# Convolution and experts on one core: the steps from a tile's sum to its list rows set into fewer slots, two scatters per slot

## The chip, the cores and the metric

The kernel runs on one core of a Trainium2 chip. The core has five engines that work side by side, each through its own list of instructions in order: PE (TensorE, matrix products), DVE (VectorE), ACT (ScalarE), POOL (GpSimd) and SP (SyncE, which here only issues transfers). They wait for one another through semaphores. The metric is device time of one execution in microseconds.

## What is computed

The input is x, (4, 128, 56, 56) in float32. The first half is an involution: per pixel, a 7 x 7 kernel is made from the normalised input for each of 16 channel groups and applied to the patch around the pixel.

```
x = x + conv(ln_c(x))        # h = reduce_w . ln_c(x) + b;  kern = span_w . h + b;  sum over 49 taps of kern * patch
t = to_tokens(x)             # 12544 tokens of 128 channels
t = t + ffn(ln_t(t))         # logits = t . router_w;  top 2 of 8 experts, softmax of the two
                             # y = gate * w2 . (silu(w1 . t) * (w3 . t)), summed over the two experts
```

The kernel works the experts sparsely: every token is written as a row into the lists of its two experts, and blocks of 256 rows of a list are then worked with that expert's weights.

## The kernel before

The image is cut into 28 tiles of 448 pixels (8 rows of 56). The program is written as slots, 25 to a tile. In slot u of a tile PE makes the tap kernels of two taps (`kern`, L505), DVE multiplies them with two shifted windows of the normalised input (`prod`, L749; in slot 24 a single tap, L747, here called the closing product), and the products are added up on PE by transposing matmuls into `acc_ps` (L524). Eight pairs of slots go over POOL first, which adds two products (L863, "pair sum"; issued in slots 1, 3, 6, 9, 12, 15, 18, 21).

All other work is hung into these slots by constants: a step at constant `A` runs for tile t in slot 25 t + A, so X1_AT = 28 means slot 3 of the next tile. Within a slot, every engine does its part in the order of the code: on DVE the product, then drains of the fills of the slot before, then layernorm, sum and router steps; on POOL roots, then scatters, then block adds, then the pair sum; on PE the tap kernel, then the fills, then the additions to `acc_ps`. Nothing but semaphores ties the engines' slots together.

The chain with which this document deals runs for each tile from its sum to its rows: the sum x1 (L804), the second layernorm (`ln2`: statistics L652, L657, L661 on DVE; the reciprocal root on POOL, L823; `shift_ln2`, L665, on DVE; L601 on ACT writes the rows), a transpose (fill xn2, L459), the router's logits (L463), fifteen small router steps on DVE (L679 to L735: the two best, softmax sum `gden`, `mask`, running count `incl`, `place`, `picked`, `place_i`) with the count over the tile on PE (fill rank, L468) and an exponential on ACT (L632), and last eight scatters on POOL (`hand_out`, L830), two choices by four quarters of the tile.

Expert blocks: block m starts when enough tiles are in the lists to be sure that some list holds 256 rows (`tiles_for(m)`), IN_LISTS + LOAD_AHEAD slots after that tile's start, and at least SPACING = 6 (in the tail 4) slots after the block before. SP loads rows and weights 7 slots earlier and waits for the scatters of all tiles needed. A block takes a transpose (xt, L474), three fills hid (L484 to L486) drained by ACT (silu) and DVE (L776), a fill y (L492), and two adding scatters to out on POOL (`add_block`, L842), which wait until those of the block before have landed. The 105 blocks run between the slots of the convolution, and the last of them after it, in slots from 700 on (the tail).

All fills (xt, hid, y, xn, xn2, logits, rank, h) share three PSUM buffers `tall_ps` in the order in which they are issued: a fill waits until the third last one is drained.

## Time and profile before

| | us |
|---|---|
| median of 3 runs | 1660.46 (1656.34 to 1664.01) |
| the profiled execution | 1656.13 |
| its span | 1654.3 |
| PE, DVE, POOL, ACT busy | 1312.6, 1204.0, 1079.4, 459.4 |
| pair sums on POOL, 224 | 482.8 |
| scatters to the lists on POOL, 224 | 217.0 |
| block adds on POOL, 210 | 328.5 |

The profile covers one execution. Times are counted from the start of its span. A row of a timeline gives start, duration, engine, line, operation, what is written from what, and in brackets the idle time of the engine before it and what ended it. Busy time of an engine is no bound by itself: what matters is which wait ends last in a stretch.

### The profile page before, as it was taken

How to read it: one execution, taken by the hardware profiler on the slowest of the kernel's cores; microseconds unless marked ns; L12 is line 12 of the kernel's file. 1: busy time of each engine (PE TensorE's matmuls, PEld its weight loads, DVE VectorE, ACT ScalarE, POOL GpSimd, SP SyncE). 2: the span in 40 equal slices, each digit the busy share in tenths (PEclk: the TensorE clock that was granted, in tenths of full speed). 3: DMA queues.
4: the chain of work that ended last, by engine and by line, in shares of the span. 5: the costliest groups of instructions: out<-in, count | busy, mean ns of one | idle time of the engine just before them, and what ended most of it. 6: DMA issues, size and time to landing. Idle time of an engine off the chain costs nothing.

```text
span 1654.3 us, 28398 instructions
## 1 busy us (share of the span) xinstructions
PE 1312.6 (79%) x9044; PEld 1178.1 (71%) x9044; DVE 1204.0 (73%) x2565; ACT 459.4 (28%) x1115; POOL 1079.4 (65%) x721
## 2 busy tenths in 40 slices
PE   0788878888988889888888888888888878874762
PEld 0566767777877778777787777787778767874762
DVE  3798787888878887788787887878877887731210
ACT  3111113222322233232332233322333323242321
POOL 2446667676876668766777677866777667754434
PEclk9998889999998999999999999998999999987986
DMA  6200032343423435234341443424433244456652
GB/s 200 104 12 23 23 97 70 81 101 99 128 66 86 101 97 131 47 105 102 97 127 29 122 103 101 116 39 121 100 105 90 57 114 99 120 139 178 178 143 44
DMA packets 115087, 160.94 MB, mean 97 GB/s; under 512 B 13385, under 2 KB 91787, under 8 KB 114809
## 3 DMA queue, kind: packets, MB, share of 16 engines
q1 hardware_dynamic: 77528, 132.28, 25.9%
q0 software_dynamic: 37408, 26.84, 11.5%
q8 instruction: 72, 1.18, 0.3%
q14 instruction: 79, 0.64, 0.1%
HBM read 119.97 MB, written 41.23 MB: 97 GB/s over the span
## 4 chain that ended last, share of the span: by engine, by line
PE 30%; DVE 22%; POOL 20%; issue 18%; DMA 7%; SPq 1%; ACT 0%; POOLq 0%; ACTq 0%; DVEq 0%
PE acc_ps L524 13%; DVE prod L749 10%; POOL lists L830 8%; PE kern_ps L505 8%; POOL psum L863 6%; DMA out<-y_sb,x_blk 5%; POOL out L842 5%; PE tall_ps L492 4%; DVE place L725 3%; DVE hid L776 2%; DVE stats_ln L652 1%; DVE mask L699 1%; PE tall_ps L484 1%; DVE tdiff L685 1%; PE tall_ps L485 1%
## 5 line engine op out<-in xcount | busy, mean ns | idle before, releaser
L749 DVE TENSOR_TENSOR prod<-kern_ps,xn 128x896 f32<-128x896 f32 x672 | 727.3, 1085 | 254.6 <-PE kern_ps L505 229.5
L863 POOL TENSOR_TENSOR psum<-prod 128x896 f32<-128x896 f32 x224 | 482.8, 2216 | 302.4 <-DVE prod L749 203.6
L505 PE MATMUL kern_ps<-h_stack,span 98*128 98x448 f32 x1372 | 470.6, 427 | 140.5 <-DVE prod L749 128.8
L842 POOL DMA_INDIRECT out<-y_sb,x_blk x210 | 328.5, 1564 | 162.5 <-DMA out<-y_sb,x_blk 89.2
L505 PEld LDWEIGHTS kern_ps<-h_stack,span 98*128 98x128 f32 x1372 | 223.9, 203 | 183.1 <-DVE prod L749 167.6
L524 PE MATMUL acc_ps<-ident_sb,psum 128*112 128x128 f32 x1792 | 260.6, 293 | 45.3 <-POOL psum L863 44.9
L524 PEld LDWEIGHTS acc_ps<-ident_sb,psum 128*112 128x112 f32 x1792 | 222.9, 144 | 70.5 <-POOL psum L863 63.5
L830 POOL DMA_INDIRECT lists<-row,place_i x224 | 217.0, 969 | 67.1 <-issue 58.0
L524 PE MATMUL acc_ps<-ident_sb,prod 128*112 128x128 f32 x1904 | 256.5, 277 | 0.0
L524 PEld LDWEIGHTS acc_ps<-ident_sb,prod 128*112 128x112 f32 x1904 | 222.5, 138 | 17.8 <-issue 13.7
L582 ACT ACTIVATE silu<-tall_ps 114x256 f32<-114x256 f32 x315 | 119.9, 383 | 410.1 <-PE tall_ps L486 393.0
L484 PE MATMUL tall_ps<-xf_hi,w_blk 128*114 128x256 f32 x630 | 188.7, 300 | 24.5 <-DMA w_blk<-in_w 11.1
L776 DVE TENSOR_TENSOR hid<-tall_ps,silu 114x256 f32<-114x256 f32 x315 | 130.3, 416 | 91.9 <-ACT silu L582 82.6
L492 PE MATMUL tall_ps<-w_blk,hid 114*128 114x128 f32 x1260 | 188.2, 308 | 10.6 <-DVE hid L776 9.6
L492 PEld LDWEIGHTS tall_ps<-w_blk,hid 114*128 114x128 f32 x1260 | 184.7, 223 | 15.9 <-issue 11.4
L485 PE MATMUL tall_ps<-xf_hi,w_blk 128*114 128x256 f32 x630 | 181.5, 288 | 0.0
L486 PE MATMUL tall_ps<-xf_lo,w_blk 128*114 128x256 f32 x630 | 181.2, 288 | 0.0
L586 ACT ACTIVATE y_sb<-tall_ps,x_blk 128x128 f32<-128x128 f32 x210 | 65.6, 364 | 388.8 <-PE tall_ps L492 315.9
L484 PEld LDWEIGHTS tall_ps<-xf_hi,w_blk 128*114 128x114 f32 x630 | 117.0, 186 | 36.4 <-issue 21.9
L485 PEld LDWEIGHTS tall_ps<-xf_hi,w_blk 128*114 128x114 f32 x630 | 116.8, 185 | 6.6
L486 PEld LDWEIGHTS tall_ps<-xf_lo,w_blk 128*114 128x114 f32 x630 | 115.9, 184 | 0.0
L823 POOL TENSOR_TENSOR rstd_ln<-veps_ln,minus_half 112x4 f32<-112x4 f32 x56 | 58.2, 1039 | 35.1 <-DVE veps_ln L661 34.4
(67 smaller groups left out, 1021.9 us busy)
## 6 DMA issues: line engine op xcount, KB each, us to landing
w_blk<-w_split SPq DMA_DIRECT2D x105, 684.0 KB
w_blk<-in_w SPq DMA_DIRECT2D x105, 171.0 KB
x_blk<-lists SPq DMA_DIRECT2D x105, 130.0 KB
x_tok<-in_x SPq DMA_DIRECT2D x28, 224.0 KB, 6.9
out<-x_tok SPq DMA_DIRECT2D x28, 224.0 KB
w_split<-w_blk SPq DMA_DIRECT2D x8, 684.0 KB, 3.7
lists<-row,place_i POOLq DMA_INDIRECT x224
out<-y_sb,x_blk POOLq DMA_INDIRECT x210
```

Of the source, the lines that this page charges most:

```text
L484: mm(dst, w[:, 2 * HW + a:2 * HW + a + HC], hi, start=True, stop=False)
L485: mm(dst, w[:, a:a + HC], hi, start=False, stop=False)
L486: i = mm(dst, w[:, a:a + HC], lo, start=False, stop=True)
L492: i = mm(ps[:, a * C:(a + 1) * C], hid[:, m % 2, j, a * HALF:(a + 1) * HALF], w2_blk[:, m % WRING, j * C:(j + 1) * C], start=j == 0, stop= ...
L505: last = mm(kern_ps[:, g % 2, i, 0:N], span[:, k * C:(k + 1) * C], h_stack[:, t % 2, :], start=True, stop=True)
L524: last = mm(acc_ps[0:SUB, q * C:(q + 1) * C], src[:, a * N + q * SUB:a * N + (q + 1) * SUB], ident_sb[:], is_transpose=True, start=i == 0 ...
L582: act_f(silu[:, n % SILUS, :], ps[0:HC, 0:BLK], ACT.Silu).then_inc(s_silu, 1)
L749: i = v.tensor_tensor(pair_rows(dst), kern_ps[:, g % 2, :, 0:N].rearrange("p i (r w) -> p i r w", w=W), window(start + PAIRS[u][0], PAIRS[ ...
L776: v.tensor_tensor(hid[:, t % 2, use[2], :], ps[0:HC, BLK:2 * BLK], silu[:, n % SILUS, :], ALU.mult).then_inc(free, 1)
L830: g_.indirect_dma_start(out=lists, out_offset=where, in_=row[:, t % 2, c, q, :], in_offset=None).then_inc(s_handed[t % 2], 16)
L842: g_.indirect_dma_start(out=out, out_offset=where, in_=y_sb[:, m % YRING, a, :], in_offset=None, compute_op=ALU.add, bounds_check=TOKENS + ...
L863: g_.tensor_tensor(psum2[:, k % SRING, :], prod[:, (n - 1) % PRING, :], prod[:, n % PRING, :], ALU.add).then_inc(s_sum, 1)
```

## The change

Steps of the chain are set closer: the second layernorm's statistics take two slots instead of three and its root, shift and rows follow at 2, 3 and 4 slots after its start instead of 3, 6 and 7; xn2, logits and the router follow; the twelve groups of router steps become seven (one of them empty); and POOL issues two scatters per slot over four slots instead of one over eight. The first scatter of a tile moves from slot 55 to slot 45, and IN_LISTS from 65 to 51, so that blocks start 14 slots earlier. No step is added or taken away.

```diff
-XN2_AT = LN2_AT + 9
-LOGITS_AT = XN2_AT + 2
-TOP_AT = LOGITS_AT + 2
-RANK_AT = TOP_AT + 7
+XN2_AT = LN2_AT + 6
+LOGITS_AT = XN2_AT + 1
+TOP_AT = LOGITS_AT + 1
+RANK_AT = TOP_AT + 4
 PLACE_AT = RANK_AT + 1
-HAND_AT = PLACE_AT + 5
-IN_LISTS = HAND_AT + 10
+HAND_AT = PLACE_AT + 3
+IN_LISTS = HAND_AT + 6
...
-            ROUTER_STEPS = ((0,), (1, 2), (3,), (4,), (5, 6), (7, 8), (9,), (10,), (11,), (12,), (13,), (14,))
+            ROUTER_STEPS = ((0, 1, 2), (3, 4), (5, 6, 7), (8, 9, 10), (), (11, 12), (13, 14))
...
-                if step := step_at(g, LN2_AT, LN2_AT + 6):
-                    ln("ln2", step[1], step[0])
+                if step := step_at(g, LN2_AT, LN2_AT + 3):
+                    for k in ((0, 1), (2,), (), (6,))[step[1]]:
+                        ln("ln2", k, step[0])
...
-                if step := step_at(g, LN2_AT + 3):
+                if step := step_at(g, LN2_AT + 2):
                     rsqrt("ln2", step[0])
-                if step := step_at(g, HAND_AT, HAND_AT + TOPK * SUBS - 1):
-                    hand_out(*step)
+                if step := step_at(g, HAND_AT, HAND_AT + TOPK * SUBS // 2 - 1):
+                    hand_out(step[0], 2 * step[1])
+                    hand_out(step[0], 2 * step[1] + 1)
```

On POOL, in a middle tile, this stood from pair sums 1 and 3 on (`lists<-row` is a scatter, `out<-y_sb` a block's two adds, `rstd` a root, `psum2` a pair sum):

```order
L863 TENSOR_TENSOR psum2<-prod 128x896 x2
L823 TENSOR_TENSOR rstd_ln1<-veps_ln1,minus_half 112x4
L830 DMA lists<-row,place_i 104448x130 x2
L863 TENSOR_TENSOR psum2<-prod 128x896
L823 TENSOR_TENSOR rstd_ln2<-veps_ln2,minus_half 112x4
L830 DMA lists<-row,place_i 104448x130
L842 DMA out<-y_sb,x_blk 13056x128 x2
L830 DMA lists<-row,place_i 104448x130 x2
L863 TENSOR_TENSOR psum2<-prod 128x896
L830 DMA lists<-row,place_i 104448x130 x3
L863 TENSOR_TENSOR psum2<-prod 128x896
```

And now, from pair sum 18 of a tile to pair sums 6 and 9 of the next:

```order
L865 TENSOR_TENSOR psum2<-prod 128x896
L831 DMA lists<-row,place_i 104448x130 x4
L865 TENSOR_TENSOR psum2<-prod 128x896
L831 DMA lists<-row,place_i 104448x130 x4
L843 DMA out<-y_sb,x_blk 13056x128 x2
L865 TENSOR_TENSOR psum2<-prod 128x896 x2
L824 TENSOR_TENSOR rstd_ln1<-veps_ln1,minus_half 112x4
L843 DMA out<-y_sb,x_blk 13056x128 x2
L824 TENSOR_TENSOR rstd_ln2<-veps_ln2,minus_half 112x4
L865 TENSOR_TENSOR psum2<-prod 128x896 x2
```

The scatters moved from between pair sums 3 and 12 to around pair sum 21, and a block add stands between the two roots.

On DVE, slots 5 to 10 of a middle tile before, from the second layernorm's variance (`veps_ln2`) to its shift:

```order
L661 TENSOR_SCALAR veps_ln2<-mv_ln2 112x4
L749 TENSOR_TENSOR prod<-kern_ps,xn 128x896
L776 TENSOR_TENSOR hid<-tall_ps0,silu 114x256
L749 TENSOR_TENSOR prod<-kern_ps,xn 128x896
L776 TENSOR_TENSOR hid<-tall_ps1,silu 114x256
L665 SCALAR_TENSOR_TENSOR shift_ln1<-mv_ln1,rstd_ln1 112x4
L749 TENSOR_TENSOR prod<-kern_ps,xn 128x896
L776 TENSOR_TENSOR hid<-tall_ps2,silu 114x256
L749 TENSOR_TENSOR prod<-kern_ps,xn 128x896
L769 TENSOR_TENSOR xf_lo<-tall_ps0,xf_hi 128x256
L665 SCALAR_TENSOR_TENSOR shift_ln2<-mv_ln2,rstd_ln2 112x4
```

And now, slots 5 to 8:

```order
L661 TENSOR_SCALAR veps_ln2<-mv_ln2 112x4
L749 TENSOR_TENSOR prod<-kern_ps,xn 128x896
L776 TENSOR_TENSOR hid<-tall_ps2,silu 114x256
L749 TENSOR_TENSOR prod<-kern_ps,xn 128x896
L776 TENSOR_TENSOR hid<-tall_ps0,silu 114x256
L665 SCALAR_TENSOR_TENSOR shift_ln2<-mv_ln2,rstd_ln2 112x4
L749 TENSOR_TENSOR prod<-kern_ps,xn 128x896
L665 SCALAR_TENSOR_TENSOR shift_ln1<-mv_ln1,rstd_ln1 112x4
```

The shift that needs POOL's root stood five products behind its variance, and stands two products behind it now, ahead of the first layernorm's.

On PE, slots 11 and 12 before, from a fill y to the first product of a fill hid:

```order
L492 MATMUL tall_ps1<-w2_blk,hid 128x128 x6
L455 MATMUL tall_ps2<-ident_sb,tok1 128x112 x4
L505 MATMUL kern_ps<-h_stack,span 128x448 x2
L484 MATMUL tall_ps0<-xf_hi,w_blk 114x256
L485 MATMUL tall_ps0<-xf_hi,w_blk 114x256
```

And now, from the end of a fill hid in slot 11 to the next one in slot 12:

```order
L486 MATMUL tall_ps1<-xf_lo,w_blk 114x256
L455 MATMUL tall_ps2<-ident_sb,tok1 128x112 x4
L463 MATMUL tall_ps0<-router_sb,xn2 112x8 x4
L505 MATMUL kern_ps<-h_stack,span 128x448 x2
L484 MATMUL tall_ps1<-xf_hi,w_blk 114x256
```

The fill of slot 12 took a buffer last used before slot 11; now it takes the one that the hid of slot 11 has filled.

## Rows read from the trace of the kernel before

**Rows 1.** The page, section 1: busy time, share, instructions.

```profile
PE 1312.6 (79%) x9044; PEld 1178.1 (71%) x9044; DVE 1204.0 (73%) x2565; ACT 459.4 (28%) x1115; POOL 1079.4 (65%) x721
```

**Rows 2.** Timeline of DVE: closing products of tiles 4, 26 and 27.

```profile
246.39 0.62 DVE L747 TENSOR_TENSOR prod<-kern_ps,xn 128x448 f32<-128x448 f32 x1
...
1396.92 0.61 DVE L747 TENSOR_TENSOR prod<-kern_ps,xn 128x448 f32<-128x448 f32 x1
...
1445.66 0.62 DVE L747 TENSOR_TENSOR prod<-kern_ps,xn 128x448 f32<-128x448 f32 x1
```

**Rows 3.** Timeline of DVE, tile 14: products 8, 14 and 18.

```profile
733.92 1.09 DVE L749 TENSOR_TENSOR prod<-kern_ps,xn 128x896 f32<-128x896 f32 x1 [0.57 <-PE kern_ps L505]
...
745.59 1.09 DVE L749 TENSOR_TENSOR prod<-kern_ps,xn 128x896 f32<-128x896 f32 x1 [2.20 <-PE kern_ps L505]
...
753.07 1.09 DVE L749 TENSOR_TENSOR prod<-kern_ps,xn 128x896 f32<-128x896 f32 x1 [0.38 <-PE kern_ps L505]
```

**Rows 4.** Timeline of POOL, tile 14: a pair sum, two scatters, a block's adds.

```profile
719.40 2.10 POOL L863 TENSOR_TENSOR psum<-prod 128x896 f32<-128x896 f32 x1 [6.17 <-PE acc_ps L524]
...
744.17 0.96 POOL L830 DMA_INDIRECT lists<-row,place_i  x1 [0.17 <-issue]
745.43 0.94 POOL L830 DMA_INDIRECT lists<-row,place_i  x1 [0.30 <-issue]
...
749.90 1.61 POOL L842 DMA_INDIRECT out<-y_sb,x_blk  x1 [0.17 <-issue]
751.81 1.57 POOL L842 DMA_INDIRECT out<-y_sb,x_blk  x1 [0.31 <-issue]
```

**Rows 5.** Timelines of DVE and POOL: small operations that meet a pair sum.

```profile
719.57 1.98 DVE L725 TENSOR_TENSOR place<-incl,before 112x32 f32<-112x32 f32 x1
...
217.74 0.60 DVE L665 SCALAR_TENSOR_TENSOR shift_ln<-mv_ln,rstd_ln 112x4 f32<-112x4 f32 x1
...
216.20 2.11 POOL L863 TENSOR_TENSOR psum<-prod 128x896 f32<-128x896 f32 x1
218.25 1.04 POOL L823 TENSOR_TENSOR rstd_ln<-veps_ln,minus_half 112x4 f32<-112x4 f32 x1
...
262.32 2.57 DVE L661 TENSOR_SCALAR veps_ln<-mv_ln 112x4 f32<-112x4 f32 x1
...
262.74 2.13 POOL L863 TENSOR_TENSOR psum<-prod 128x896 f32<-128x896 f32 x1
```

**Rows 6.** Groups by line, whole span: busy us, mean ns of one.

```profile
L685 DVE TENSOR_TENSOR tdiff<-top 112x32 f32<-112x32 f32 x28 | 74.8, 2671 | 0.0
...
L699 DVE TENSOR_TENSOR mask<-hot 112x32 f32<-112x32 f32 x28 | 23.7, 848 | 0.0
```

**Rows 7.** Stretches of tile 14: busy of five engines, granted clock, DMA.

```profile
725.70:729.10 3.40, 3.40 (x18) 3.40 (x17) 3.40 (x10) 0.62 (x2) 2.58 (x3) 0.50 0.31 75
...
732.00:748.00 16.00, 14.58 (x118) 13.63 (x117) 11.52 (x18) 7.87 (x21) 13.78 (x12) 1.00 0.27 69
```

**Rows 8.** Timeline of PE, tile 14: fills y, transposes, in slots 3, 4, 17, 18.

```profile
725.47 2.56 PE L492 MATMUL tall_ps<-w_blk,hid 114*128 114x128 f32 x12
727.82 1.67 PE L524 MATMUL acc_ps<-ident_sb,psum 128*112 128x128 f32 x8
...
751.12 1.50 PE L492 MATMUL tall_ps<-w_blk,hid 114*128 114x128 f32 x12
...
754.36 1.03 PE L524 MATMUL acc_ps<-ident_sb,prod 128*112 128x128 f32 x8
```

**Rows 9.** Timelines of DVE and POOL, tail: places, last scatter, block adds.

```profile
1482.96 0.21 DVE L735 TENSOR_REDUCE place_i<-picked 112x8 uint32<-112x64 f32 x1
...
1505.07 0.98 POOL L830 DMA_INDIRECT lists<-row,place_i  x1 [0.30 <-issue]
...
1523.42 1.54 POOL L842 DMA_INDIRECT out<-y_sb,x_blk  x1 [12.70 <-ACT y_sb L586]
...
1643.61 1.54 POOL L842 DMA_INDIRECT out<-y_sb,x_blk  x1 [2.46 <-DMA out<-y_sb,x_blk]
```

More of the change, by code:

```diff
@@ L625, in _ @@
                     normalise("ln1", step[0])
-                if step := step_at(g, LN2_AT + 7):
+                if step := step_at(g, LN2_AT + 4):
                     normalise("ln2", step[0])
-                if step := step_at(g, LN2_AT + 8):
+                if step := step_at(g, LN2_AT + 6):
                     second_rows(step[0])
-                if step := step_at(g, TOP_AT + 2):
+                if step := step_at(g, TOP_AT + 1):
                     act_once.wait_ge(s_rt, RT * step[0] + 3)
```

## Prediction, written before the changed kernel was run

> **What bounds the kernel now.** I read the page first, then the closing products of the tiles, then one tile slot by slot on DVE and POOL, then the tail. No engine is full, and POOL, with which the change deals most, is busy 65% of the span [rows 1]. So an average tells little, and the unit is the tile of 25 slots. Tile 4 closes (its single product, L747) at 246.39 and tile 26 at 1396.92: 22 tiles in 1150.5 us, 52.3 us each [rows 2]. After the last closing product, at 1445.66, some 208 us are left, almost 13% of the span, in which only expert blocks run. These are two places with two limits, and the change works on both.
>
> Inside a tile I split at product 8. In tile 14 it starts at 733.92 and product 18 ends at 754.16 (753.07 plus 1.09): 20.2 us [rows 3]. The other 32.1 us of a tile run from the end of product 18 to the start of product 8 of the next. Ahead of product 14 DVE waits 2.20 us for PE [rows 3]; PE in turn had waited for pair sum 9, which stood behind scatters on POOL.
>
> Two things must be seen on POOL. First, its prices: a pair sum 2.10, one scatter to the lists every 1.26, a block's two adds to out 3.48 and a gap [rows 4], a reciprocal root 1.04 [rows 5]. Second, its hold on DVE. `place` (two inputs in SBUF) starts at 719.57, 0.17 after the pair sum of 719.40, takes 1.98 us and ends with it [rows 4, 5]. An operation of DVE that meets a running pair sum waits it out. Where the order puts such operations right behind product 1, 18 or 21, on which POOL starts a pair sum, they pay.
>
> **The change part by part.**
>
> *POOL's order, in each tile.* The eight scatters leave slots 5 to 12, where one at a time stood between other work, and stand in pairs in slots 20 to 23. What they are moved past: pair sum 21, the block add of slot 24, pair sums 1 and 3, and the root of the second layernorm, which now has a block add directly ahead of it (slot 5) and pair sum 6 directly behind. From product 18 POOL has this row without a pause: pair sums 18, 21, 1, 3 and 6 (5 x 2.10 = 10.5), eight scatters with their gaps (2 x 4.9 = 9.8), two block adds with gaps (7.4), two roots (2.1): 29.8, and 0.2 of handover, so 30.0 us [rows 4, 5]. DVE, which does not pay for `tdiff` and `place` there any more, would want the second layernorm's root (`shift_ln2`, slot 7) after 32.1 less some 5.5: gone are 2.7 of `tdiff` and 0.8 of `mask` on average [rows 6], 1.9 of `place`, and, as an estimate, 2.1 for `top_at`, `scan` and eight small operations of 0.1 to 0.2; `picked`, which now stands behind product 18, pays 2 there. That is 26.5. The root ends at 28 and pair sum 6 at 30. So a wait that was nobody's, DVE on POOL's root, becomes the one that ends last, and everything queued behind it on DVE waits too: product 8, hence PE's tap kernel 10, hence the fills of xn2 and logits. The stretch of 32.1 becomes 30.0: **-2.1 us a tile.**
>
> *Slots 8 to 18.* Four terms against 20.2. PE's third use of the three tall buffers comes back one slot early: hid of slot 12 takes the buffer of hid of slot 11, which DVE empties only behind product 12. PE stands 1.7 us there (product 1.05, drain 0.4, handover): +1.7. The 2.20 wait of slot 14 goes, since no scatter delays pair sum 9, and what is late next is PE's ordinary work: -1.6. The softmax sum `gden` now stands behind product 15, on which a pair sum starts: +1.9, less 0.5 that DVE waited there before. `tdiff` falls under PE's wait of slot 12, and slots 17 and 18 lose `top` and `tdiff`: -1.0. Sum: **+0.5**.
>
> *PE's clock.* In tile 14 PE idled twice, for products 2 and 3, and the clock granted right after was 0.50 (1.2 GHz); twelve matmuls of a y fill took 2.56 against 1.50 us at full clock, eight transposes 1.67 against 1.03 [rows 7, 8]: 1.06 and 0.64, 1.7 us for one such stretch. In slots 9 to 15 it was 1.00 before [rows 7]. Now PE idles in slot 7 (3.2 us in tiles without a fourth block, 1.6 in the others) and in slot 12 (1.7): I take 1.3 stretches a tile, **+2.2**, between 0 (the old row's 1.00 stays) and 2.3 stretches, 3.9.
>
> So a tile takes 30.0 + 20.7 + 2.2 = 52.9 instead of 52.3, times 23 tiles (5 to 27): **+14 us**, with ends at -37 and +53. Tiles 0 to 4 have few or no block adds on POOL; I count them at nothing (within 3 us either way). Blocks now start 14 slots earlier and two more of them start before slot 700; since the tiles they come into are bound by POOL's row, their matmuls cost nothing there, and up to 5 us if that cover is thin. On SP the block loads move with them, and still stand three slots behind the last scatter's, so no queue is held longer.
>
> *The tail.* From the closing product to the last scatter of tile 27 it takes 59.4 us (1445.66 to 1505.07), although its places were ready at 1482.96 [rows 2, 9]: POOL had eight scatters of tile 26 and six block adds ahead. From there the blocks that need the last tile go through one by one, 18 block adds 7.07 us apart (1523.42 to 1643.61, 17 steps) [rows 9]; that part is the same afterwards. Now four scatters of tile 26 are left at the closing product (3.5 us), then the adds of slots 699, 705, 711 and 718, each waiting for the landing of the one before (7 to 8 us a step), the root between them (1.0), six scatters, an add, two scatters: 44 us. Places are ready at about 28, so they don't decide. **-15.4 us**, between -8 (the eight scatters alone) and -22 (two block adds at 7 us more, no wait for places).
>
> The sum: 14 - 15.4 = -1.5 us. The profiled execution took 1656.13 (span 1654.3 and 1.8 around it), so 1654.6; the median of the three runs, 1660.46, is 4.3 above it, and on that footing I forecast **1659 us**: no change that can be told (0.5%, 8.3 us, is about what a measurement tells).
>
> *Who gets the port.* The one place where 2 us a tile hang on a race is `shift_ln2`, released by the root that pair sum 6 follows. The rows go both ways. At 217.74 a `shift_ln` met the pair sum of 216.20, ended at 218.34 with it and so got in while the root that starts at 218.25 was coming up behind it. At 262.32 `veps_ln` began 0.42 ahead of the pair sum of 262.74 and still ended with it, after 2.57 us [rows 5]. The Trainium skill, SBUF — State Buffer, section "SBUF: two separate sides", says of the port that VectorE and GpSimd share that whichever of the two starts first gets it for the whole instruction and the other fully blocks. By that rule pair sum 6 wins here, for POOL starts its next operation within 0.1 us of the last one's end, and the time is the forecast's 1659; with the row of 217.74 it would be the first rival's. The row of 262.32 differs from the rule: the earlier starter lost.
>
> **The rivals.**
> *DVE slips in (faster).* `shift_ln2` goes between root and pair sum 6. For it the row of 217.74; against it, that operation had long been waiting, while this one is only released by the root's end. It takes 2.05 off each of 23 tiles, 47 us: 1612.
> *PE's clock and the tall buffers (slower).* The wait of slot 12 is new, stands in every tile and falls into an already thinned stretch, so the clock goes down after slot 7 and again after slot 12 in every tile, 2.3 stretches instead of my 1.3: one more of 1.7 in each of 23 tiles, 39 us, gives 1698. The kernel is slower by over 0.5% from 0.43 us a tile above my count. For it: the wait of slot 14 before was 2.20 and is replaced by one of 1.7 on PE itself; against it: tile 14's stretch ended after one y fill and eight transposes.
> *Nothing waits (faster).* POOL's idle time, 35% of the span, takes in the scatters, tiles stay at 52.3 and only the tail counts: 1645. Against it, the row of 30.0 us is longer than DVE's 26.5.
>
> **How the numbers follow.** Forecast 0.48, DVE slips in 0.20, low clock 0.22, nothing waits 0.10. The forecast's own spread (clock 0 to two stretches for part of the tiles, tail -8 to -22) is 1635 to 1683: about 0.09 of its 0.48 is under 1652, 0.26 within 0.5%, 0.13 above 1669. Faster 0.20 + 0.10 + 0.09 = 0.39; same 0.26; slower 0.22 + 0.13 = 0.35. The range reaches into both outer rivals: 1615 to 1698.
>
> **What would show it.** Tiles 5 to 27: closing products 52.9 apart; POOL without a gap from pair sum 18 to 6; DVE idle 1 to 4 us ahead of `shift_ln2`, and that operation or its wait ending with pair sum 6; PE waiting 1.7 us for `hid` in slot 12; `gden` and `picked` at 2 us, `place`, `mask` and `scan` at 0.2; clock 0.5 after slot 7. Tail: last scatter 44 us after the closing product, block adds 7 us apart as before. I am wrong if tiles differ from 52.9 by more than 1 us, if `shift_ln2` waits for nothing, or if the last scatter is not earlier.

## Result and profile after

The changed kernel takes 1718.89 us (median of 4, 1710.29 to 1723.43) against 1658.4 of the kernel before beside it: ratio 1.035, 95% interval 1.030 to 1.041. It is slower by 60 us, where 1659 was forecast and 1698 was the upper end. The profiled execution, the longest of the four, took 1723.43, its span 1721.6. Two executions among those reported below were disturbed: the profiled one of the row "and hid behind" (1718.68), so that only the times of that kernel are used, and one of 4211.91 us of the row "the same, one per slot", which the ratio leaves out.

Section 1 of the page of after, to be held against [rows 1], and the closing products of tiles 4, 26 and 27 in DVE's timeline, against [rows 2]:

```profile
PE 1336.9 (78%) x9044; PEld 1184.3 (69%) x9044; DVE 1254.7 (73%) x2565; ACT 462.2 (27%) x1117; POOL 1077.5 (63%) x721
```

```profile
253.89 0.61 DVE L747 TENSOR_TENSOR prod<-kern_ps,xn 128x448 f32<-128x448 f32 x1
...
1466.92 0.61 DVE L747 TENSOR_TENSOR prod<-kern_ps,xn 128x448 f32<-128x448 f32 x1
...
1517.80 0.62 DVE L747 TENSOR_TENSOR prod<-kern_ps,xn 128x448 f32<-128x448 f32 x1
```

Tiles 5 to 27 take 1263.9 us (1517.80 - 253.89) instead of 1199.3, 55.0 each instead of 52.1. Tiles 0 to 4 take 7.5 more, the stretch behind the last closing product 4.8 less. Nearly all of the loss is in tiles 5 to 27.

DVE's timeline of after, tile 14 (start, duration, engine, line, operation, in brackets idle time and its releaser), against [rows 3, 5]:

```profile
772.92 2.04 DVE L665 SCALAR_TENSOR_TENSOR shift_ln<-mv_ln,rstd_ln 112x4 f32<-112x4 f32 x1 [2.24 <-POOL rstd_ln L824]
774.89 1.08 DVE L749 TENSOR_TENSOR prod<-kern_ps,xn 128x896 f32<-128x896 f32 x1
...
791.08 1.95 DVE L705 SCALAR_TENSOR_TENSOR gden<-lsum,texp 112x4 f32<-112x4 f32 x1
...
795.65 0.19 DVE L725 TENSOR_TENSOR place<-incl,before 112x32 f32<-112x32 f32 x1
795.76 1.08 DVE L749 TENSOR_TENSOR prod<-kern_ps,xn 128x896 f32<-128x896 f32 x1
...
797.09 2.13 DVE L731 TENSOR_TENSOR picked<-hot,place 112x32 f32<-112x32 f32 x2
799.26 0.22 DVE L735 TENSOR_REDUCE place_i<-picked 112x8 uint32<-112x64 f32 x1
```

As predicted, DVE waits for POOL's root, `shift_ln2` then takes 2 us, `gden` and `picked` have taken over the waiting-out of pair sums, and `place`, which took 1.98, takes 0.19. POOL's timeline behind product 18 of the same tile, against [rows 4]:

```profile
796.93 2.10 POOL L865 TENSOR_TENSOR psum<-prod 128x896 f32<-128x896 f32 x1 [0.35 <-DVE prod L749]
799.76 0.99 POOL L831 DMA_INDIRECT lists<-row,place_i  x1 [0.73 <-PE acc_ps L524]
...
810.56 0.94 POOL L831 DMA_INDIRECT lists<-row,place_i  x1 [0.30 <-issue]
811.80 1.60 POOL L843 DMA_INDIRECT out<-y_sb,x_blk  x1 [0.30 <-issue]
813.71 1.56 POOL L843 DMA_INDIRECT out<-y_sb,x_blk  x1 [0.30 <-issue]
814.74 4.70 POOL L865 TENSOR_TENSOR psum<-prod 128x896 f32<-128x896 f32 x2
819.55 1.04 POOL L824 TENSOR_TENSOR rstd_ln<-veps_ln,minus_half 112x4 f32<-112x4 f32 x1
822.41 1.60 POOL L843 DMA_INDIRECT out<-y_sb,x_blk  x1 [1.82 <-DMA out<-y_sb,x_blk]
824.31 1.54 POOL L843 DMA_INDIRECT out<-y_sb,x_blk  x1 [0.30 <-issue]
825.33 1.61 POOL L824 TENSOR_TENSOR rstd_ln<-veps_ln,minus_half 112x4 f32<-112x4 f32 x1
826.36 2.62 POOL L865 TENSOR_TENSOR psum<-prod 128x896 f32<-128x896 f32 x1
```

and the shift that the last root releases, in DVE's timeline:

```profile
826.97 2.04 DVE L665 SCALAR_TENSOR_TENSOR shift_ln<-mv_ln,rstd_ln 112x4 f32<-112x4 f32 x1 [3.27 <-POOL rstd_ln L824]
```

POOL's is the row of the prediction, in its order, with two things more. The first scatter (799.76) starts 0.73 us after pair sum 18 has ended: it needs `place_i` (799.26, done 0.28 before it), which stands behind `picked`, which waited out that pair sum. (The bracket names PE; in the last tile the same 0.73 us, at 1511.35, is put down to `place_i`.) This idle time is 0.7 us in every tile. And the block add of slot 5 (822.41) waits 1.82 us until the add of slot 24 (811.80, 813.71) has landed; in tiles 5 to 27 such waits are 32.3 us, in 20 tiles. The add's rows last 1.6 us, but its landing takes longer; the list of DMA issues for those two, and for the two adds of slot 17 (793.17 and 795.02), ends with the median us from issue to landing. Of the first pair the first landed 3.8 us after its issue and the second 7.8 (third view, of the same two):

```profile
out<-y_sb,x_blk POOLq DMA_INDIRECT x2, 5.8
```

```profile
out<-y_sb,x_blk POOLq DMA_INDIRECT x2, 3.4
```

```profile
DMA to landing us min/median/max: 3.8/5.8/7.8
```

Two things stand beside the slow one. The eight scatters (799.76 to 811.50) are on the same queue directly ahead of it. And SP, which waits for the scatters of a tile before it loads blocks from the lists, starts its loads with it: in tiles 5 to 27 the first load is issued 0.2 to 0.6 us after the last scatter has landed. SP's timeline, and the stretch behind it (columns as in [rows 7], DMA share 0.92):

```profile
813.11 0.39 SPq L408 DMA_DIRECT2D x_blk<-lists  x1
813.71 0.35 SPq L415 DMA_DIRECT2D w_blk<-w_split  x1
```

```profile
814.00:822.00 8.00, 4.72 (x32) 3.66 (x32) 7.96 (x24) 0.62 (x2) 6.48 (x4) 1.00 0.92 228
```

Which of the two makes the landing late is settled under "The landing wait". The Trainium skill, Perfetto Trace Analysis, section "DMA Instruction — SWDGE (GPSIMD)", says that the end shown for a transfer issued by GpSimd is the end of writing its descriptors, not of moving the data. The rows agree: 1.6 us shown, 3.4 and 5.8 (in the median) until landing.

What waits in after, us in total, times, longest:

```profile
POOL out L843 <- DMA out<-y_sb,x_blk: 97.7, 36, 7.2
DVE shift_ln L665 <- POOL rstd_ln L824: 72.0, 25, 12.0
PE tall_ps L484 <- DVE hid L776: 33.3, 22, 1.5
```

These are sums of the whole span; the longest wait of each of the first two is in the tail. In tiles 5 to 27 the wait for the root is 58.8 us in 23 tiles, at most 3.9.

Slots 8 to 12 and 12 to 18 of tile 14 (columns as in [rows 7]), and PE in slot 10 (kernel fill, transposes of xn2, additions), against [rows 8]:

```profile
774.90:782.30 7.40, 6.18 (x36) 5.53 (x36) 4.62 (x8) 5.88 (x16) 4.67 (x4) 0.77 0.16 24
782.30:796.90 14.60, 12.25 (x92) 11.20 (x93) 13.77 (x38) 5.41 (x11) 7.88 (x5) 1.00 0.11 10
```

```profile
776.02 1.11 PE L505 MATMUL kern_ps<-h_stack,span 98*128 98x448 f32 x2 [2.72 <-DVE prod L749]
776.93 0.95 PE L459 MATMUL tall_ps<-ident_sb,row 112*128 112x112 f32 x4
777.67 1.81 PE L524 MATMUL acc_ps<-ident_sb,psum 128*112 128x128 f32 x8
```

PE idled 2.72 us while DVE waited; the eight transposing additions behind it take 1.81 instead of 1.03 [rows 8], and the granted clock of the stretch is 0.77. In the next stretch, into which PE's wait of 1.5 us in slot 12 falls, it is 1.00.

The tail on POOL, against [rows 9]:

```profile
1534.10 1.54 POOL L843 DMA_INDIRECT out<-y_sb,x_blk  x1 [7.21 <-DMA out<-y_sb,x_blk]
...
1554.43 1.53 POOL L843 DMA_INDIRECT out<-y_sb,x_blk  x1 [8.03 <-ACT y_sb L586]
...
1570.75 0.97 POOL L831 DMA_INDIRECT lists<-row,place_i  x1 [0.30 <-issue]
...
1589.88 1.55 POOL L843 DMA_INDIRECT out<-y_sb,x_blk  x1 [14.38 <-ACT y_sb L586]
...
1710.91 1.54 POOL L843 DMA_INDIRECT out<-y_sb,x_blk  x1 [2.50 <-DMA out<-y_sb,x_blk]
```

The last scatter starts 53.0 us after the closing product (59.4 before, 44 predicted); from 1589.88 the block adds go 7.12 us apart (17 steps; 7.07 before).

### The profile page after: what moved, and what is told of

It is laid out like the page before. It is cut to its first block and busy times, and to the rows that moved or that the text cites. A ratio compares the mean times of both kernels' runs of the same rounds, so it can differ in the third digit from the quotient of the medians.

```text
span 1721.6 us, 28379 instructions
## 1 busy us (share of the span) xinstructions
PE 1336.9 (78%) x9044; PEld 1184.3 (69%) x9044; DVE 1254.7 (73%) x2565; ACT 462.2 (27%) x1117; POOL 1077.5 (63%) x721
## 5 line engine op out<-in xcount | busy, mean ns | idle before, releaser
L865 POOL TENSOR_TENSOR psum<-prod 128x896 f32<-128x896 f32 x224 | 494.5, 2269 | 355.4 <-DVE prod L749 352.7
L505 PE MATMUL kern_ps<-h_stack,span 98*128 98x448 f32 x1372 | 481.3, 433 | 189.4 <-DVE prod L749 177.2
L524 PE MATMUL acc_ps<-ident_sb,psum 128*112 128x128 f32 x1792 | 257.7, 291 | 14.2 <-POOL psum L865 13.6
L524 PE MATMUL acc_ps<-ident_sb,prod 128*112 128x128 f32 x1904 | 267.1, 285 | 0.0
L524 PEld LDWEIGHTS acc_ps<-ident_sb,prod 128*112 128x112 f32 x1904 | 234.3, 140 | 24.2 <-issue 14.7
L484 PE MATMUL tall_ps<-xf_hi,w_blk 128*114 128x256 f32 x630 | 194.3, 308 | 39.9 <-DVE hid L776 33.3
L485 PE MATMUL tall_ps<-xf_hi,w_blk 128*114 128x256 f32 x630 | 186.2, 296 | 0.0
L492 PE MATMUL tall_ps<-w_blk,hid 114*128 114x128 f32 x1260 | 166.1, 284 | 6.6 <-DVE hid L776 6.6
L492 PEld LDWEIGHTS tall_ps<-w_blk,hid 114*128 114x128 f32 x1260 | 159.5, 200 | 14.0 <-issue 4.7
L484 PEld LDWEIGHTS tall_ps<-xf_hi,w_blk 128*114 128x114 f32 x630 | 122.2, 194 | 55.0 <-DVE hid L776 42.6
L485 PEld LDWEIGHTS tall_ps<-xf_hi,w_blk 128*114 128x114 f32 x630 | 121.9, 194 | 7.0
L576 ACT ACTIVATE xf_hi<-tall_ps 128x256 fp32r<-128x256 f32 x105 | 39.8, 379 | 278.3 <-PE tall_ps L474 278.3
```

The costliest lines, as they stand in the source:

```text
L484: mm(dst, w[:, 2 * HW + a:2 * HW + a + HC], hi, start=True, stop=False)
L485: mm(dst, w[:, a:a + HC], hi, start=False, stop=False)
L492: i = mm(ps[:, a * C:(a + 1) * C], hid[:, m % 2, j, a * HALF:(a + 1) * HALF], w2_blk[:, m % WRING, j * C:(j + 1) * C], start=j == 0, stop= ...
L505: last = mm(kern_ps[:, g % 2, i, 0:N], span[:, k * C:(k + 1) * C], h_stack[:, t % 2, :], start=True, stop=True)
L524: last = mm(acc_ps[0:SUB, q * C:(q + 1) * C], src[:, a * N + q * SUB:a * N + (q + 1) * SUB], ident_sb[:], is_transpose=True, start=i == 0 ...
L865: g_.tensor_tensor(psum2[:, k % SRING, :], prod[:, (n - 1) % PRING, :], prod[:, n % PRING, :], ALU.add).then_inc(s_sum, 1)
```

## Experiments

Medians, and ratios to the kernel before beside each; the rest from the profiled execution: mean us of a tile (5 to 27), of the stretch from the end of product 18 to the start of product 8, of products 9 to 12 and 13 to 18 (these three over tiles 6 on), and us from the end of the last closing product to the end.

| kernel | us | ratio, 95% | tile | 18 to 8 | 9-12 | 13-18 | tail |
|---|---|---|---|---|---|---|---|
| before | 1658.4 | | 52.1 | 32.0 | 6.0 | 13.1 | 208 |
| **after** | 1718.9 | 1.030-1.041 | 55.0 | 31.7 | 7.9 | 14.4 | 203 |
| adds one slot later | 1706.4 | 1.025-1.032 | 54.7 | 31.2 | 8.1 | 14.5 | 204 |
| hid behind tile fills | 1679.4 | 1.008-1.015 | 53.6 | 31.9 | 7.9 | 12.8 | 201 |
| both | 1704.5 | 1.018-1.029 | 54.3 | 30.8 | 9.5 | 13.3 | 200 |
| two outputs | 1613.4 | 0.963-0.975 | 52.4 | 30.5 | 6.7 | 14.2 | 147 |
| add between scatters | 1671.9 | 1.005-1.010 | 52.7 | 30.6 | 6.9 | 14.2 | 197 |
| before, two outputs | 1605.0 | 0.962-0.972 | 52.4 | 32.1 | 6.0 | 13.0 | 156 |
| chain only | 1565.2 | 0.939-0.946 | 47.7 | 25.4 | 6.9 | 14.3 | 211 |
| pairs of scatters only | 1724.7 | 1.033-1.042 | 55.3 | 30.7 | 6.0 | 17.4 | 209 |
| chain, blocks' new slots | 1714.9 | 1.030-1.036 | 53.8 | 28.7 | 8.8 | 15.6 | 220 |
| the same, adds later | 1743.2 | 1.041-1.052 | 55.2 | 26.1 | 12.2 | 16.3 | 215 |
| and hid behind | 1686.8 | 1.009-1.021 | | | | | |
| chain, scatters' new slots | 1646.7 | 0.990-0.996 | 51.4 | 30.6 | 7.3 | 12.9 | 208 |
| the same, one per slot | 1603.2 | 0.957-0.967 | 49.9 | 29.0 | 7.2 | 12.9 | 206 |
| chain only, last tile early | 1562.5 | 0.935-0.943 | 47.9 | 25.5 | 7.0 | 14.4 | 207 |

My theory after the result was that POOL's row, longer than summed by the landing wait, sets the stretch from product 18 to 8; the rival, that PE (its buffers, its clock) sets the tile and the row fills time that is there anyway.

### The row's last part: adds one slot later

```diff
-HID_AT, Y_AT, ADD_AT = (3, 4, 5), 8, 10
+HID_AT, Y_AT, ADD_AT = (3, 4, 5), 8, 11
```

> The changed kernel with ADD_AT 11 instead of 10: every block add is issued one slot later on POOL, so the one that stood in slot 5, directly ahead of the second layernorm's root, stands behind it in slot 6. Theory (POOL's row from product 18 to that root sets the tile, and the add of slot 5 with its 1.7 us wait for a landing is part of it): the root ends some 5 us earlier, shift_ln2 no longer waits (72 us in 25 tiles become under 10), and the stretch from product 18 to product 8, 31.8 us, becomes DVE's own 29.3: 23 x 2.5 = 57 off 1719, so 1662 us (1650 to 1680). Rival (the tile is set by PE, its clock and the tall buffers, and the row on POOL only fills time that is there): under 0.5 us a tile, 1708 to 1719 us.

The wait on the root goes as expected (72.0 to 4.0 us), the time does not: 0.3 us a tile in the profiled executions, 12.5 us in all by the medians, just under the rival's 1708. The edit moves every block add, and so has a second effect, which neither theory had: the add of slot 18, which stood ahead of pair sum 18, now stands behind it and ahead of the scatters. From the start of pair sum 18 to that of pair sum 1 it is 20.95 us in tile 14 (740.84 to 761.79) instead of 17.81 (796.93 to 814.74). An add is taken out of the row's end, and one is put into its front:

```profile
740.84 2.10 POOL L865 TENSOR_TENSOR psum<-prod 128x896 f32<-128x896 f32 x1 [3.92 <-DVE prod L749]
743.09 1.54 POOL L843 DMA_INDIRECT out<-y_sb,x_blk  x1 [0.16 <-issue]
```

So pair sums 1 and 3 come 3 us later, and DVE meets them. DVE and POOL in slot 4 of tile 14:

```profile
762.45 4.04 DVE L661 TENSOR_SCALAR veps_ln<-mv_ln 112x4 f32<-112x4 f32 x1
```

```profile
761.79 4.66 POOL L865 TENSOR_TENSOR psum<-prod 128x896 f32<-128x896 f32 x2
```

Pair sums 1 and 3 run back to back, as they do in after, and an operation that alone takes 0.15 to 0.25 us (as in the chain-only kernel below), and 1.4 to 1.8 in 21 tiles of after, waits both out. PE waits as well: in tiles 5 to 27 70.4 us for pair sum 1 (10.9 in after), and 21.6 for pair sum 6, ahead of which the add of slot 5 now stands. What it would give to shorten the row at its end alone, with no add behind pair sum 18, no run shows.

### PE's wait in slot 12

```diff
-    USES[_g] = [("xt", m) for m in XT_OF.get(_g, ())] + [("hid", m, j) for m, j in HID_OF.get(_g, ())]
-    USES[_g] += [("y", m) for m in Y_OF.get(_g, ())]
+    USES[_g] = [("xt", m) for m in XT_OF.get(_g, ())] + [("y", m) for m in Y_OF.get(_g, ())]
     USES[_g] += [(name, (_g - slot) // SLOTS) for name, slot in TILE_USES
                  if (_g - slot) % SLOTS == 0 and 0 <= (_g - slot) // SLOTS < TILES]
+    USES[_g] += [("hid", m, j) for m, j in HID_OF.get(_g, ())]
```

> The changed kernel with one thing in another order: in a slot the hid fills of a block go behind the tile's fills (xn, xn2, logits, rank, h) instead of ahead of them, so that the hid of slot 12 takes the tall buffer of xn and not that of the hid of slot 11. Theory (PE's wait of 1.5 us in slot 12 is the new order's, and each such wait also lowers the clock afterwards): the 33 us that PE waits for a drain of hid by DVE go to under 5, slots 9 to 12 go from 7.9 to 6.5 us, 1.4 to 2.2 us in each of 22 tiles: 1671 to 1690 us. Rival (another wait, pair sum 9 or the logits drain, is next and as late): 1708 us or more.

As the theory had it in total: no wait for a drain of hid is left at L484, a tile is 1.4 us shorter, 40 us in all by the medians (33 by the profiled executions). Not where it had it: products 9 to 12 stay at 7.9, products 13 to 18 give 1.6. And not with its second half: behind this wait the clock of after was 1.00 in tile 14 (the row from 782.30), so it lowered no clock there. So the price of this wait (+1.7 in the prediction) was about right.

> The changed kernel with both: ADD_AT 11 (alone 1706 us) and the hid fills behind the tile's fills (alone 1679 us). Theory (both take time out of stretches that follow each other, so they add up): 52.5 to 53.2 us a tile, 1662 to 1675 us. Rival (one lets the other's gain through, since with POOL's row ahead of the root shorter PE reaches slots 8 to 12 in time): under 1650 us. Other rival (POOL's row sets the whole tile, so only one counts): 1676 us or more.

Together they give less than the second alone (1704.5 against 1679.4). That is in the range of the other rival, but not by its reason, since the second alone gives 40 us: with the adds moved, `veps` and PE wait again as above (slot 4 takes 6.1 us in both kernels that have it, 3.6 in after).

### The landing wait

To take away what the add of slot 5 waits for, odd blocks add to a second copy of the output (the output then lacks their part), and each tile's sum is stored to both:

```diff
+        out2 = nc.dram_tensor("out2", (TOKENS + PADROWS, C), F32).ap()
...
-                pool_once.wait_ge(s_added, 32 * m)
+                pool_once.wait_ge(s_added[m % 2], 32 * (m // 2))
...
-                    g_.indirect_dma_start(out=out, out_offset=where, in_=y_sb[:, m % YRING, a, :], in_offset=None,
+                    g_.indirect_dma_start(out=(out, out2)[m % 2], out_offset=where, in_=y_sb[:, m % YRING, a, :], in_offset=None,
```

> The changed kernel with two copies of the output in DRAM: even blocks add to the one, odd blocks to the other (so the output lacks the odd blocks' part), each tile's sum is stored to both, and a block add waits for the landing of the block before the last only. That takes away what the add of slot 5 waits for behind the eight scatters of the queue (1.7 us in 13 of 20 tiles, 0.8 in 7) and the wait between the block adds of the tail. Theory (this wait is a part of POOL's row, which is as long as the tile's stretch from product 18 to product 8): 1.0 to 1.5 us less in each of 23 tiles, 23 to 35 us, tiles 5 to 27 together 1230 to 1240 us instead of 1264, and 20 to 60 us less tail, 1625 to 1675 us in all. Rival (the wait overlaps with the pair sums' and DVE's own waits): tiles 5 to 27 stay within 8 us of 1264, and only the tail is shorter.

Faster than expected: tiles 5 to 27 take 58 us less, the tail 56 less. Half of the tiles' gain (1.2 of 2.5 each) is POOL's row, the other half products 9 to 12 (1.2), in which PE of tile 14 now idles 1.17 us ahead of kernel fill 10 instead of 2.72 and the clock stays at 1.00. On the mean of tiles 5 to 27 that idle time is 2.0 instead of 3.5 and the clock of products 9 to 12 0.89 instead of 0.73. This kernel has more stores and a shorter tail, so the next one keeps the output and the same POOL instructions and changes their order alone: the add of slot 24 between the fourth and the fifth scatter.

```diff
-                if step := step_at(g, HAND_AT, HAND_AT + TOPK * SUBS // 2 - 1):
+                if step := step_at(g, HAND_AT, HAND_AT + 1):
...
                     add_block(m)
+                if step := step_at(g, HAND_AT + 4):
+                    for k in range(4, TOPK * SUBS):
+                        hand_out(step[0], k)
```

> The changed kernel with POOL's row in another order and nothing else: the block add of slot 24 stands between the fourth and the fifth scatter of a tile (right behind pair sum 21) instead of behind all eight, so the row is as long as before but the add's transfers have only four scatters ahead of them on the queue, and four more scatters of POOL's time until the add of slot 5. Theory (the landing that the add of slot 5 waits for is late because of the scatters queued ahead, and this wait with the low clock behind it is 2.5 us of a tile): the add of slot 5 waits for nothing, 52.2 to 53.2 us a tile, tiles 5 to 27 1200 to 1225 us instead of 1264, in all 1658 to 1683 us. Rival (these adds land late in that slot for another reason, as the traffic of block loads; or the time goes to another wait, as with ADD_AT 11): 54 us a tile or more, 1700 us or more.

The theory's numbers hold: 1671.9, tiles 5 to 27 1212.7 us. POOL's timeline of tile 14 (the add of slot 24, the next one and the root behind it), its landing in the list of DMA issues, DVE's shift and the stretch of slots 8 to 12:

```profile
733.12 1.60 POOL L843 DMA_INDIRECT out<-y_sb,x_blk  x1 [0.17 <-issue]
...
747.20 1.61 POOL L843 DMA_INDIRECT out<-y_sb,x_blk  x1 [0.20 <-issue]
...
750.15 1.60 POOL L824 TENSOR_TENSOR rstd_ln<-veps_ln,minus_half 112x4 f32<-112x4 f32 x1
```

```profile
out<-y_sb,x_blk POOLq DMA_INDIRECT x2, 3.3
```

```profile
751.79 2.05 DVE L665 SCALAR_TENSOR_TENSOR shift_ln<-mv_ln,rstd_ln 112x4 f32<-112x4 f32 x1 [0.69 <-POOL rstd_ln L824]
```

```profile
753.77:759.90 6.13, 4.86 (x36) 4.07 (x36) 4.65 (x8) 5.62 (x16) 3.75 (x3) 1.00 0.60 196
```

The add lands after 3.3 us instead of 5.8, the next add waits for nothing, DVE waits 0.69 instead of 2.24 in that tile (1.3 instead of 2.6 on the mean), and the clock is 1.00 (0.87 instead of 0.73 on the mean; in about every second tile it is still 0.78). With that the change costs 13.4 us in the tiles (the prediction: 14). That the two are so near is in part luck: the row takes 30.6 us instead of 30.0, and the rest of a tile 22.1 instead of 22.9.

The theory's reason does not hold. The add of slot 5 (747.20) has only four scatters ahead of it since the add before, all landed when SP's loads began (743.24); it lands late all the same, after 7.0 us in the median of its two rows, and nothing waits for that. SP's timeline, and the list of DMA issues for the add of slot 5:

```profile
743.24 0.40 SPq L408 DMA_DIRECT2D x_blk<-lists  x1
```

```profile
out<-y_sb,x_blk POOLq DMA_INDIRECT x2, 7.0
```

Over tiles 5 to 27 of three kernels, median us from issue to landing of the first and the second row of an add:

| kernel, add | scatters ahead of it on the queue | block loads beside it | landing |
|---|---|---|---|
| after, slot 17 | none | none | 3.3, 3.3 |
| after, slot 24 | eight | begin about when the second row is issued | 3.8, 7.6 |
| after, slot 5 | none since the add before | running | 4.9, 6.8 |
| add between scatters, slot 24 | four, then pair sum 21 | none | 3.3, 3.4 |
| add between scatters, slot 5 | four, landed | running | 6.0, 7.3 |
| pairs of scatters only, slot 7 | six, two of them directly ahead | none | 3.3, 3.3 |

An add lands late where block loads run beside it, with or without scatters ahead, and in 3.3 us where none do, even directly behind scatters. So what delays the add of slot 24 is not the queue of scatters but the loads that their landing lets SP start; in the other order the add has landed (738.27 in tile 14) before they begin. Of the rival its reason was right, the traffic of block loads, and its time (1700 us or more) was not, since the new order takes the add out of that traffic too.

> The kernel before with the same two copies of the output as the changed kernel had in the run above (odd blocks add to a second copy, so the output lacks their part), which takes the landing waits of block adds out of it too. Theory (but for those waits the change is what the sum of the prediction said, 0.6 us a tile more and a tail some 5 to 15 us shorter): tiles 5 to 27 1190 to 1202 us (the kernel before waits for landings almost in the tail alone), tail 145 to 160 us, 1585 to 1605 us in all, against the changed kernel's 1613. Rival (the landing waits cost the kernel before as much, and the loss is elsewhere): 1560 us or less.

The kernel before loses nothing in its tiles to landings (1204 us with two outputs, 2 above the theory's range, 1199 without; its 24.0 us of such waits in the tiles are covered by others), and with them out of both kernels the change makes no difference that can be told: 1605.0 and 1613.4, ratios 0.967 and 0.969 to the kernel before with intervals that overlap. In tiles 5 to 27 these two differ by 1.5 us.

### The two halves of the change

The chain packed, scatters and blocks where they were:

```diff
-HAND_AT = PLACE_AT + 3
-IN_LISTS = HAND_AT + 6
+HAND_AT = PLACE_AT + 13
+IN_LISTS = HAND_AT + 10
...
-                if step := step_at(g, HAND_AT, HAND_AT + TOPK * SUBS // 2 - 1):
-                    hand_out(step[0], 2 * step[1])
-                    hand_out(step[0], 2 * step[1] + 1)
+                if step := step_at(g, HAND_AT, HAND_AT + TOPK * SUBS - 1):
+                    hand_out(*step)
```

> The chain packed as in the change (layernorm, xn2, logits, router), but the scatters at their old place, one per slot in slots 5 to 12, and the blocks at their old start (HAND_AT 55, IN_LISTS 65). Theory (the packing itself takes the DVE operations out from under pair sums, and what costs is POOL's row of scatters and add ahead of the root): shift_ln2 waits for nothing, tdiff, place, mask and scan save 5 us a tile and gden and picked cost 4 of it back, so a tile takes 50.5 to 52 instead of 52.3 and the time is 1617 to 1652 us, faster than the kernel before. Rival (the packing of the router costs by itself, through PE's clock and the fills): the tile stays above 53, 1680 us or more.

Faster than the theory said, and the version that beats both kernels: 1565.2 us, 0.943 of the kernel before. `shift_ln2` waits for the root 1.4 us in all, none of it in tiles 5 to 27, and the stretch from product 18 to 8, 32.0 before, is 25.4, near what the prediction had DVE want (26.5) and POOL's row refuse. The reason is not the theory's: DVE's busy time is the same (42.3 us a tile before, 42.5 now, since `mask`, 2.2 on the mean, and `shift_ln2`, 1.9, now wait out pair sums), and its idle time falls from 9.9 to 5.2. Part of that is PE, which waits 5.3 us for pair sums in tiles 5 to 27 instead of 37.0; the rest stays open.

Pairs of scatters alone, in slots 5 to 8 of the kernel before:

```diff
-                if step := step_at(g, HAND_AT, HAND_AT + TOPK * SUBS - 1):
-                    hand_out(*step)
+                if step := step_at(g, HAND_AT, HAND_AT + TOPK * SUBS // 2 - 1):
+                    hand_out(step[0], 2 * step[1])
+                    hand_out(step[0], 2 * step[1] + 1)
```

> The kernel before with only the scatters changed: two per slot, in slots 5 to 8 instead of 5 to 12, nothing else moved. Theory (what stands on POOL ahead of the root and of the pair sums is what costs): three more scatters of 1.26 us stand ahead of pair sum 9, for which PE already waited 2.2 us, and two more ahead of the second root, so 1 to 3 us a tile: 1680 to 1725 us. Rival (the number of scatters per slot is immaterial, POOL has idle time enough): within 8 us of 1658.

4 per cent slower, as the theory had it: pair sum 9 comes behind eight scatters and a block's adds, and PE waits for it in slot 14 (94.7 us in tiles 5 to 27, 23.6 before):

```profile
789.05 1.96 PE L524 MATMUL acc_ps<-ident_sb,psum 128*112 128x128 f32 x8 [4.90 <-POOL psum L864]
```

Then the chain-only kernel with one half of the move each: the blocks, the scatters in pairs, the scatters singly. The second diff is that of the scatters singly (IN_LISTS stays at 65); for the pairs the lines of `hand_out` of the change stand with it.

```diff
-IN_LISTS = HAND_AT + 10
+IN_LISTS = HAND_AT + 21
```

```diff
-HAND_AT = PLACE_AT + 13
-IN_LISTS = HAND_AT + 10
+HAND_AT = PLACE_AT + 3
+IN_LISTS = HAND_AT + 20
```

> The chain-only kernel (packed chain, scatters one per slot in slots 5 to 12) with IN_LISTS raised by 11 to 76, so that blocks start in the same slots of a tile as in the changed kernel (8, 14, 20; block adds in slots 18, 24 and 5; hid in 11 to 13 beside xn and logits), one tile later than there. The chain-only kernel took 1565 us, 47.7 a tile. Theory A (the place of the scatters on POOL is what the change loses on; the place of the blocks costs little): 48 to 50 us a tile, and 14 to 20 us more tail for two more blocks in it, 1575 to 1630 us. Theory B (the place of the blocks costs: an add ahead of the root, hid beside logits): 51 to 54 us a tile, 1655 us or more.

> The chain-only kernel with the scatters where the changed kernel has them (two per slot in slots 20 to 23), blocks as before (start in 22, 3, 9; block adds in slots 7, 13, 19). Theory A (eight scatters between pair sums 18 and 21 put off pair sums 21, 1 and 3 by up to 10 us, and these then meet DVE's small operations of slots 3 to 8, whatever the blocks do): 50 to 52 us a tile, 1610 to 1665 us. Theory B (scatters there cost only together with the block adds of slots 24 and 5): 47.5 to 48.5 us a tile and a tail shorter by 5 to 15, 1550 to 1575 us.

> As the last one, but one scatter per slot, in slots 20 to 24 and 0 to 2, so that five of the eight stand behind pair sum 21 instead of four, and half of those ahead of it are gone. Theory A (what counts is how many scatters stand ahead of pair sums 1 and 3 and of the roots, not how many per slot): within 10 us of the kernel with two per slot. Theory B (two per slot is what costs, as in the kernel before, where pairs alone cost 3.7 us a tile): at least 30 us faster than with two per slot.

The blocks' new slots alone cost 6.1 us a tile (the first of the two expectations further down has 54.3 us a tile and 6.6; the trace shows 53.8), theory B of the first: an add ahead of the root (59.6 us of waits by DVE, 24 times), hid beside logits (31.8 us of PE). The scatters' new slots alone cost 3.7, theory A of the second in its time, but by pair sum 21, which stands behind a block add and four scatters and for which PE and then DVE wait: PE 79.6 us in 22 tiles, and only 7.3 for pair sum 1; from product 0 to product 1 it is 8.1 us on the mean instead of 2.9. DVE in tile 14:

```profile
719.07 1.09 DVE L749 TENSOR_TENSOR prod<-kern_ps,xn 128x896 f32<-128x896 f32 x1 [8.35 <-PE kern_ps L505]
```

Singly they cost 2.2 a tile, 43 us less in all, in the range of theory B of the third. But two scatters instead of four then stand ahead of pair sum 21, and PE's waits for it fall from 79.6 to 25.4 us; so the number ahead of that pair sum can explain it, and a cost of two per slot as such is not shown. Both moves together cost 7.2, less than the 9.8 of their sum, since much of both falls on the same stretch: from product 18 to 8 the blocks cost 3.3, the scatters 5.2, both 6.3.

Last, the kernel with the blocks in their new slots with ADD_AT 11, and with that and the fill order of above:

> The chain-only kernel with its blocks in the changed kernel's slots (1715 us, 54.3 us a tile) and ADD_AT 11, so that block adds stand in slots 19, 0 and 6 on POOL, where it idles ahead of pair sum 1 and is not yet at the root's next follower, and no add stands between the two roots. Theory (of the 6.6 us a tile that the place of the blocks costs, the add ahead of the root is some 2.5): shift_ln2 no longer waits (59.6 us in 24 tiles become under 10), 51.5 to 53 us a tile, 1650 to 1685 us. Rival (as in the changed kernel, where this brought 0.6 us a tile, the wait goes to another lock): 53.5 us or more a tile, 1697 us or more.

> The one before with the hid fills of a block behind the tile's own fills in a slot, so that the hid of slot 12 doesn't take the buffer of the hid of slot 11. Theory (the rest of what the place of the blocks costs is this wait, the low clock behind it and the kernels of slots 12 and 13 that it puts off): 2 to 3 us a tile less than without, 48.5 to 51 us a tile, within 60 us of the chain-only kernel's 1565 plus 15 for its later blocks. Rival (hid beside xn and logits costs PE that time in any order): less than 1 us a tile.

The first lost where a gain was expected (its rival was right, and short): the root comes in time (2.4 us of waits), but the add now stands ahead of pair sum 6, and PE waits for that at the next addition (63.7 us in 22 tiles); behind that wait the granted clock of tile 14 is 0.50, from 774.5 to 782.0:

```profile
774.56 1.96 PE L524 MATMUL acc_ps<-ident_sb,psum 128*112 128x128 f32 x8 [3.57 <-POOL psum L864]
```

The fill order gives 56 us back there, 2.4 a tile if it all falls into the tiles, as its theory had it; the total it named (within 60 us of 1580) is missed by 47, so the rest of what the place of the blocks costs is more than this wait.

### The tail

```diff
-                if step := step_at(g, HAND_AT, HAND_AT + TOPK * SUBS - 1):
+                if (step := step_at(g, HAND_AT, HAND_AT + TOPK * SUBS - 1)) and step[0] < TILES - 1:
                     hand_out(*step)
+                if (step := step_at(g, PLACE_AT + 3, PLACE_AT + 6)) and step[0] == TILES - 1:
+                    hand_out(step[0], 2 * step[1])
+                    hand_out(step[0], 2 * step[1] + 1)
```

> The chain-only kernel with the eight scatters of the last tile alone issued ten slots earlier, in pairs in slots 720 to 723, so that they stand ahead of four of the block adds of the tail on POOL. In the chain-only kernel the last scatter comes 60.7 us after the closing product and the first block add that needs it 20 us later, at 80.9. Theory (the tail hangs on POOL's order, each block add ahead of a scatter costing 4 to 8 us for the landing of the one before): last scatter at some 38 us, the rest follows less what the adds put off cost, 12 to 20 us off: 1545 to 1553 us. Rival (the chain of block adds, 7 us apart, sets the end and the adds put off take the time back): 1560 to 1567 us.

The rival: the last scatter comes 11.6 us earlier (from end to end 49.1 us after the closing product instead of 60.7), the end 4 us, and 1562.5 can't be told from 1565.2. The adds of two more blocks stand behind that scatter, and the adds follow one another by landings. With two outputs, where they do not, the tail is 52 to 56 us shorter.

## Why the prediction was wrong, point by point

- **DVE's side**: right to 0.6 us. 26.5 were worked out until DVE wants the root; in after it comes there at 27.1 (31.7 less 2.04 of the shift and 2.6 of waiting, on the mean). `veps`, which waits out 1.4 to 1.8 us in 21 tiles, was not counted.
- **The row on POOL and who waits**: right in DVE at the root, in `shift_ln2` ending with pair sum 6 and in PE behind it, wrong in its length: 30.0 us against 31.7. This is the step that failed. The add of slot 24 was costed by POOL's issue time (3.48 and a gap), and of the block loads the prediction said that they still stand three slots behind the last scatter, "so no queue is held longer". In the program's slots they do; in time they start when the last scatter lands, and the add now stands directly behind that scatter. Its second row lands after 7.6 us instead of 3.3, and the next add waits, 1.4 us a tile. The row was also not without a pause: 0.7 us ahead of the first scatter, for `place_i`, were not in the sum. Without the landing wait the row takes 30.6 (with the add between the scatters) or 30.5.
- **The clock**: +2.2 had been taken for 1.3 stretches of low clock. With the longer row PE's idle time ahead of kernel fill 10 is 3.5 us on the mean instead of 2.0, and products 9 to 12 take 7.9 instead of 6.9. That 1.0 hangs on the same wait. Product 8 to product 18 as a whole was forecast at 22.9 us and takes 23.3.
- **The tiles' sum**: 14 us predicted, 64.6 measured; 51 of these go with the order of one add among the scatters, and 13.4 are left.
- **Who gets the port**: pair sum 6, in every tile from 5 to 27. The first rival (DVE slips in) is refuted: pair sum 6 ends at 828.98, the shift at 829.01, and all 23 waits for the root in these tiles end so (the other two of the 25 are in tile 0 and in the tail, where no pair sum follows). The rule of the Trainium skill, SBUF — State Buffer, section "SBUF: two separate sides", agrees here. The row of 262.32, which the prediction held against it, does not show an earlier starter losing to the pair sum: POOL was still in a scatter when `veps` began, and what `veps` met first stays open. POOL's timeline of the kernel before:

```profile
261.78 0.94 POOL L830 DMA_INDIRECT lists<-row,place_i  x1 [0.30 <-issue]
```

- **The second rival** (clock and tall buffers, 1698): its sign was right and part of its mechanism is the clock's 1.0, but it put the cause at PE's wait of slot 12, which cost what the forecast said (1.4 against 1.7) and was followed by a clock of 1.00 in tile 14.
- **The tail**: -15.4 predicted, -4.8 measured. The last scatter came at 53.0 instead of 44: the adds ahead of it waited 7.21 us for the landing of an add that stood directly behind eight scatters, as in the tiles, 4.36 for the next and 8.03 for y, where 7 to 8 a step including issue had been taken. And the end follows the scatter only in part: 4.8 of 6.5 us here, 4 of 11.6 above.
- **Tiles 0 to 4**: +7.5 where nothing was counted, within 3 either way. They vary from 245 to 256 us between the kernels, by 3 between two whose code is the same there. What of it is the change stays open.
- **The range**: its lower half rested on gains, its upper end on one rival; no bound was set for the landing of the add, though the text itself listed what the scatters were moved past.

## What to carry to other kernels

A transfer that gets a new neighbour can land later although it is issued as fast as before: ask which transfers of other queues will run beside it, and which of them its new neighbour lets start, list who waits for its landing, and price that apart from the issue. When an experiment gives the number that was expected, look whether its reason is in the rows too: the one that put the add between the scatters was built on the wrong reason. When a chain is packed, undo the moves of neighbours one at a time: here the packing was worth 5.7 per cent and the moves that came with it (blocks' phase, scatters' place) took it all and more. A wait removed from one engine of a contended pair can reappear at the next operation that meets it, so two gains measured alone need not add.

## What the runs showed of the hardware beyond expectation

- Two rows of a block add landed 3.3 us after issue where no block load ran beside them, even directly behind scatters on the same queue, and 4.9 to 7.6 us after it where block loads on another queue ran beside them (DMA share 0.92 in tile 14 of after).
- A small DVE operation on 112x4 (`veps`, one tensor in) waited out two pair sums in a row, 4.04 us.
- The low clock can follow one idle wait of PE, but an idle time does not tell it alone: in the same stretch the granted clock was 0.77 after an idle time of 2.72 us (after, tile 14), and 1.00 after 1.17 (two outputs, tile 14) and after 3.20 (add between scatters, tile 15).
